# Contexts of a fused attention kernel: padded rows, blocks of 128 rows, and another order of the first transfers

## The edit

- On the host, `ctx_nat` is padded to 128 rows, and `load_context` becomes one transfer (`NAT_DMAS` 32 becomes 16).
- A new input `ctx_blocks` holds the evidence contexts of each pair of batches as 6 blocks of 128 rows of 2 x 512 numbers. A block is fetched with one transfer; the semaphore targets fall from 32 to 16.
- The start on SP: the queries of the second half of the batches are stacked after the first item's keys and have their own semaphore; context 4 follows them; contexts 5 to 7 and the modulation weights are issued in periods 0 to 2.
- The weights of `w1` come in four parts, in periods 0 to 3. The statistics buffers are rearranged for it (`STATS_SLOTS`), and DVE takes 4 contexts before its first maximum and the others in periods 0 to 3.
- POOL clears the second key buffer after `hat2` of item 0, ACT writes its ones after the values of item 0.
- In period 0, PE's `S0` and `S1` stand first. In period -1 the values stand before `MTa` and the last keys behind `MTb`.
- `GUESTS` and `BANKS` are written anew: `mods` moves from period 0 to 2, `anch` from 3 to 4; in `e0a` and `e0b` the products `w0` to `w2` with their vector steps move from the seam of two periods to `M2.6` of the first, `g2` and `o0` to `o2` with them; other steps move by a few places. At the end, `proj` of `e3a` moves from period 22 to 20, its first MLP product before the end of period 23.

```diff
-NAT_DMAS = 32
-NAT_SPLIT = 112
+NAT_DMAS = 16
...
- 'pre': {('dve', 0): 'mods:M0.1 scales:M1.4 gates:M1.5 twice:M1.5',
-         ('dve', 3): 'anch:part1',
-         ('pe', 0): 'mods:S1',
-         ('pe', 3): 'anch:PV5',
-         ('pool', 0): 'keys0:norm keys1:hat2 pads0:hat2 pads1:hat2 ones:hat2',
-         ('sp', 2): 'w1:s1.2'}}
...
+ 'pre': {('dve', 2): 'mods:part1',
+         ('dve', 3): 'scales:O gates:O twice:sum1',
+         ('dve', 4): 'anch:M2.5',
+         ('pe', 2): 'mods:PV5',
+         ('pe', 4): 'anch:S11',
...
         def load_context(sp, to, n, loaded):
 
-            sp.dma_start(to[0:NAT_SPLIT, :, :], ctx_nat[n, 0:NAT_SPLIT]).then_inc(loaded, 16)
-            sp.dma_start(to[NAT_SPLIT:CK, :, :], ctx_nat[n, NAT_SPLIT:CK]).then_inc(loaded, 16)
-
-        def stack_queries(sp, ready, stacked, parts=range(3)):
+            sp.dma_start(to, ctx_nat[n]).then_inc(loaded, 16)
+
+        def stack_queries(sp, ready, stacked, parts=range(3), halves=range(2)):
 
             for part in parts:
                 ready(sp, part)
                 for slot, (_, qpart) in enumerate(SLOTS):
                     if qpart == part:
                         rows = slot_rows(slot)
-                        for h in range(2):
+                        for h in halves:
...
+                if eng == "pe" and p == 0:
+                    order = ["S0", "S1", *[n for n in order if n not in ("S0", "S1")]]
...
-                return ev_slots[at], (ev_loaded[at], 32 * ((12 * self.h + index) // EV_SLOTS + 1))
+                return ev_slots[at], (ev_loaded[at], 16 * ((12 * self.h + index) // EV_SLOTS + 1))
...
                     kind, k, i = index // 6, index % 6 // NJ, index % NJ
-                    for t in range(2):
-                        n = HB * self.h + 2 * k + t
-                        if kind == 0:
-                            sp.dma_start(block[:, t, 0:KB], ctx_T[n][:, i * KB:(i + 1) * KB]).then_inc(into, 16)
-                        else:
-                            sp.dma_start(block[0:CK, t, :].rearrange("p (c k) -> p c k", c=4), ctx_nat[n][:, 4 * i:4 * i + 4, :])\
-                                .then_inc(into, 16)
+                    sp.dma_start(block, ctx_blocks[2 * self.h + k, NJ * kind + i]).then_inc(into, 16)
...
-            -1: {"pe": "T0:M1.2 T1:M1.6 T2:M2.0 K0:M2.3 K1:M2.7 K2:M2.7 V0:MTb V1:MTb V2:MTb",
-                "act": "T0:- T1:- T2:- k0.0:- K0:- k0.1:- K1:- k0.2:shift1 K2:shift1 V0:shift1 V1:shift1 V2:shift1"},
+            -1: {"pe": "T0:M1.2 T1:M1.6 T2:M2.0 K0:M2.3 K1:M2.7 V0:M2.7 V1:M2.7 V2:M2.7 K2:MTb",
+                "act": "T0:- T1:- T2:- k0.0:- K0:- k0.1:- K1:- V0:- V1:- V2:- k0.2:shift1 K2:shift1"},
...
+        STATS_FIRST = 4
+
+        STATS_SLOTS = {2: 3, 3: 2, 5: 3, 6: 2}
+
+        def weights_slot(k):
+            at = W_AT["L1_Wq"][0] + k * NC * D
+            return at, at + NC * D if k < 3 else W_L3
 
         def stats_buffer(n):
 
-            at = W_AT["L1_Wq"][0] + (n - 2) % 5 * NC * D
-            spare = tok[0:CK, 7:11, :].rearrange("p a k -> p (a k)")[:, 0:NC * D] if n == 6 else                 w_sb[0:CK, at:at + NC * D]
-            return spare.rearrange("p (c k) -> p c k", k=D)
+            spare = w_sb[:, slice(*weights_slot(STATS_SLOTS[n]))] if n in STATS_SLOTS else \
+                tok[:, 7:11, :].rearrange("p a k -> p (a k)")
+            return spare[:, 0:NC * D].rearrange("p (c k) -> p c k", k=D)
...
-            stack_queries(sp, queries_ready(d0), a0.qstacked, (0, 1))
+            stack_queries(sp, queries_ready(d0), a0.qstacked, (0, 1), (0,))
             sp.wait_ge(keys_cleared, 1)
             a0.run("sp", sp, -2, beside=lambda name, p: name == "s0.0" and
-                   stack_queries(sp, queries_ready(d0), a0.qstacked, (2,)))
-            for n in range(STATS_FIRST, 7):
-                load_context(sp, stats_buffer(n), n, stats_loaded[n])
-            w0, w1 = W_AT["L2_W_mod"][0], W_AT["L1_Wq"][0]
-            sp.dma_start(w_sb[:, w0:w1], weights[:, w0:w1]).then_inc(loaded_wm, 16)
-            sp.wait_ge(stats_done, STATS_AT[2] + 1)
-            load_context(sp, stats_buffer(7), 7, stats_loaded[7])
+                   stack_queries(sp, queries_ready(d0), a0.qstacked, (2,), (0,)))
+            stack_queries(sp, queries_ready(d0), later_queries, halves=(1,))
+            load_context(sp, stats_buffer(4), 4, stats_loaded[4])
             sp.wait_ge(keys_cleared, 2)
-            for p in a0.periods(-1):
+            a0.run("sp", sp, -1)
+            for p in a0.periods():
+                if p < 4:
+                    sp.wait_ge(stats_done, p + 3)
+                if p < 3:
+                    load_context(sp, stats_buffer(p + 5), p + 5, stats_loaded[p + 5])
+                if p == 1:
+                    w0, w1 = W_AT["L2_W_mod"][0], W_AT["L1_Wq"][0]
+                    sp.dma_start(w_sb[:, w0:w1], weights[:, w0:w1]).then_inc(loaded_wm, 16)
+                if p < 4:
+                    w0, w1 = weights_slot((0, 1, 3, 2)[p])
+                    if p == 2:
+                        sp.wait_ge(stats_done, 6)
+                    elif p == 3:
+                        sp.wait_ge(stats_done, 7)
+                    sp.dma_start(w_sb[:, w0:w1], weights[:, w0:w1]).then_inc(loaded_w1, 16)
...
-            for u in range(2):
-                pool.memset(kstack[:, u, :, :].bitcast(F32), 0.0).then_inc(buffers_ready, 1)
-            pool.wait_ge(buffers_ready, 2)
+            pool.memset(kstack[:, 0, :, :].bitcast(F32), 0.0).then_inc(buffers_ready, 1)
...
-            for p in a0.periods(-2):
+            a0.run("pool", pool, -2, beside=lambda name, p: name == "hat2" and
+                   pool.memset(kstack[:, 1, :, :].bitcast(F32), 0.0).then_inc(buffers_ready, 1))
+            for p in a0.periods(-1):
...
+            act.wait_ge(buffers_ready, 2)
+            fill(key_stack(1)[SHIFT_ROW:SHIFT_ROW + 2, :], bf16_ones[:, :], 1.0).then_inc(keys_cleared, 1)
...
+    rows = np.zeros((B, D, NC, D), nat.dtype)
+    rows[:, 0:CK] = nat
+    flat = nat.transpose(0, 3, 2, 1).reshape(B, D, NJ, KB).transpose(0, 2, 1, 3)
+    ctx_blocks = np.zeros((B // 2, 2 * NJ, D, 2, 4 * D), nat.dtype)
+    for t in range(2):
+        ctx_blocks[:, 0:NJ, :, t, 0:KB] = flat[t::2]
+        ctx_blocks[:, NJ:, 0:CK, t] = nat[t::2].reshape(B // 2, CK, NJ, 4 * D).transpose(0, 2, 1, 3)
```

91 lines of the change are left out of this document (46 added, 45 removed), and 183 rows, old and new, of the table GUESTS.

## The program it belongs to

```python
# x (8, 56, 128), ctx (8, 1500, 128), cond (8, 128)
# layer 0
q = ada_ln(x, cond, Wss_q) @ Wq + bq
k, v = split(ada_ln(ctx, cond, Wss_kv) @ Wkv + bkv)
x = x + attention16(q, k, v) @ Wp + bp
# layer 1
nx = layer_norm(x) * gamma + beta
weights = softmax((nx @ Wq) @ (ctx @ Wk).T * 128 ** -0.5)
evidence = weights @ (ctx @ Wv)
combined = concatenate([nx, evidence, cond])
probs = softmax(combined @ router_W + router_b)
h = silu(combined @ e_w1 + e_b1)                      # three experts
routed = sum(probs * (h @ e_w2 + e_b2))
g = sigmoid(silu(combined @ gate_w1 + gate_b1) @ gate_w2 + gate_b2)
x = x + g * (routed @ out_w + out_b)
# layers 2 and 3
x = x + gate_a * attention16_self(modulate(ln(x))) @ W_proj
x = x + attention16(ln(x) @ W_qc, [ln](ctx) @ W_kvc) @ W_cproj   # layer 3: ctx as it is
x = x + gate_m * mlp(modulate(ln(x)))
```

## The kernel as it stood

| | before |
|---|---|
| median of 3 runs | 873.31 us (870.72 to 874.67) |
| profiled execution: time | 873.29 us |
| profiled execution: span | 871.5 us |
| mean granted TensorE clock | 0.955 of 2.4 GHz |
| PE / DVE / ACT / POOL busy | 90% / 67% / 59% / 44% of the span |
| bytes moved | 106.55 MB, mean 122 GB/s |

### Its profile

One profiled execution on the slowest core, in us unless ns is written; L12 is line 12 of the kernel. 1 busy time (PEld: TensorE's weight loads), 2 busy tenths in 40 slices (PEclk: granted clock), 3 DMA queues, 4 the chain that ended last, 5 costly groups with the idle time before them and its releaser, 6 DMA issues.

```text
span 871.5 us, 23503 instructions
## 1 busy us (share of the span) xinstructions
PE 780.7 (90%) x9735; PEld 548.0 (63%) x9735; DVE 580.4 (67%) x1344; ACT 514.1 (59%) x826; POOL 386.8 (44%) x540
## 2 busy tenths in 40 slices
PE   6659999997699899967889999899999989999986
PEld 4227667765466576546657776666667666666664
DVE  7945778673288477722873777766778847777824
ACT  8435767665155567642654778565766646777552
POOL 8754767753017277620261775525332514333000
PEclk9797999999799999989996999999999989999999
DMA  8695545835614246443250553441643423543100
GB/s 216 174 245 146 151 132 171 236 92 168 168 28 127 74 108 170 131 143 110 84 155 13 144 140 90 127 127 52 174 131 98 142 74 104 162 131 101 37 3 11
DMA packets 87230, 106.55 MB, mean 122 GB/s; under 512 B 13278, under 2 KB 79838, under 8 KB 86868
## 3 DMA queue, kind: packets, MB, share of 16 engines
q1 hardware_dynamic: 83092, 103.04, 42.9%
q10 hardware_dynamic: 4032, 2.00, 0.9%
HBM read 41.17 MB, written 0.23 MB: 48 GB/s over the span
## 4 chain that ended last, share of the span: by engine, by line
PE 74%; DMA 9%; DVE 6%; ACT 4%; POOL 4%; issue 2%; SPq 1%; POOLq 0%; ACTq 0%
PE oacc_ps L692 14%; PE ring_ps L667 14%; PE score_ps L681 12%; PE ring_ps L644 7%; PE ring_ps L651 7%; DMA tok<-ctx_nat 6%; DVE max_sb L785 3%; PE ring_ps L636 2%; PE ring_ps L1042 2%; PE ring_ps L1596 2%; DMA kstack<-part_sb 2%; PE ring_ps L657 1%; POOL kstack L2103 1%; ACT prob_sb L764 1%; PE ring_ps L1072 1%
## 5 line engine op out<-in xcount | busy, mean ns | idle before, releaser
L785 DVE TENSOR_REDUCE max_sb<-ring_ps 128x1 f32<-128x500 f32 x576 | 368.8, 673 | 122.2 <-PE ring_ps L667 120.3
L764 ACT ACTIVATE prob_sb<-score_ps 125x896 f32<-125x896 f32 x288 | 256.6, 922 | 93.8 <-PE score_ps L681 91.1
L860 POOL TENSOR_TENSOR key_sb<-key_sb,part_sb 128x500 f32<-128x500 f32 x72 | 82.4, 1144 | 318.7 <-ACT key_sb L746 318.4
L667 PE MATMUL ring_ps<-kstack,qstack 128*128 128x500 bf16 x576 | 200.0, 386 | 18.5 <-DMA kstack<-part_sb 11.8
L681 PEld LDWEIGHTS score_ps<-qstack,kstack 128*128 128x128 bf16 (+1 forms) x2304 | 141.9, 103 | 39.6 <-issue 10.8
L681 PE MATMUL score_ps<-qstack,kstack 128*128 128x112 bf16 (+1 forms) x2304 | 160.3, 216 | 1.8 <-ACT prob_sb L764 1.0
L692 PE MATMUL oacc_ps<-prob_sb,val_sb 125*32 125x168 f32 (+1 forms) x3456 | 141.6, 297 | 0.5 <-ACT prob_sb L764 0.5
L692 PEld LDWEIGHTS oacc_ps<-prob_sb,val_sb 125*32 125x32 f32 x3456 | 98.4, 110 | 49.2 <-issue 21.9
L667 PEld LDWEIGHTS ring_ps<-kstack,qstack 128*128 128x128 bf16 x576 | 52.1, 99 | 79.5 <-issue 28.4
L865 POOL TENSOR_TENSOR part_sb<-key_sb,part_sb 128x500 bf16<-128x500 f32 x72 | 82.2, 1142 | 5.1
L851 POOL TENSOR_SCALAR hat_sb<-nat_sb,norm_now 125x128 f32<-125x128 f32 x184 | 80.3, 453 | 1.4
(11 more groups left out here) (266 smaller groups left out, 984.2 us busy)
## 6 DMA issues: line engine op xcount, KB each, us to landing
kstack<-part_sb SPq DMA_DIRECT2D x432, 125.0 KB, 2.4
nat_sb<-ctx_nat SPq DMA_DIRECT2D x16, 672.0 KB
qstack<-qpart_sb SPq DMA_DIRECT2D x60, 112.0 KB, 2.3
nat_sb<-ctx_T SPq DMA_DIRECT2D x8, 750.0 KB, 4.7
ev_in<-ctx_T SPq DMA_DIRECT2D x16, 250.0 KB
ev_in<-ctx_nat SPq DMA_DIRECT2D x16, 250.0 KB
w_sb<-ctx_nat SPq DMA_DIRECT2D x5, 672.0 KB
w_sb<-weights SPq DMA_DIRECT2D x1, 3076.5 KB, 10.9
```

Source lines behind the costliest of these rows:

```text
L667: last = pe.matmul(ps[:, 0:KB], queries(p, n, D), kstack[:, u, p, j * KB:(j + 1) * KB], start=True, stop=True)
L764: return act.activation(dst, score_ps[0:CK, c % 2, :, 0:HALF], ACT.Exp)
L785: return dve.tensor_reduce(max_sb[:, p, j:j + 1], ring_ps[:, self.bank[f"{i}.{name}"], 0:KB], AX.X, ALU.max)
L860: return pool.tensor_tensor(rest, rest, part_sb[:, 0, cols], ALU.subtract)
```

## Measured

Faster: a run takes 4.5% less time than it did.

| | before | after |
|---|---|---|
| median on the same chip, us | 873.99 (870.72 to 877.65, 4 runs) | 835.01 (833.55 to 835.89, 4 runs) |
| profiled execution: span, us | 871.5 | 834.1 |
| mean granted clock | 0.955 | 0.969 |
| item 0 ends at | 97.2 | 83.8 |
| last item ends at | 844.3 | 810.4 |

The ratio is 0.9551, 95% interval 0.951 to 0.9592. The forecast was 830.0; the measured time is 5 us above it. In the tables of this document a run more than 1.5% above the fastest of the same kernel counts as slow and is left out of the median, which concerns two runs of one variant.

The account below looks back on a forecast made before the run. PE was taken as the bound in most places, with gains where it stands still or runs at its lower clock. The terms -9.9 - 6.8 + 2.6 - 27 - 2.5 = -43.6 took 873.3 to 829.7, said as 830; range 812 to 850.

Parts of the forecast that it names:

- blocks: Two evidence stretches: 128-row transfers end PE's waits for contexts, gaining 14 and 13 us, sum 27, ends 14 and 31.
- start and modulation products: Start to item 0's end: S0 earlier by 9.9 us, the rest shorter by 6.8; modulation matmuls return in period 2, +2.6.
- new places, layer 2: Moved guests and banks: same work, put at 0 with ends -6 and +8 over all 6 guest stretches.
- tail: Behind the last item: the first half's last product comes about 3 us earlier; -2.5 taken, ends 0 and -3.
- 2.4 us left for ACT's copies: First evidence stretch: allowance for gaps from ACT's copies between transposes and sums, lowering the 16.4 us ceiling to 14.
- the other bound of the step: M0.0 of item 0: some 32 us if the query cast need not wait for POOL's memset, a gain of 4.
- the maxima, values and shift rows take 20 us: Item 0, from M0.0 to S0: 24 maxima, values and shift rows take 20 us, so S0 comes at 55.0.
- at 268 GB/s: Transfers at the start: 3.8 MB queued before item 1's key stacks take 14 to 16 us at this rate.
- at 48 to 51 us: Sign for the two items with evidence: their length after the change, from 62.1 and 61.0 us.
- other signs: `ctx_nat` waits under 3 us, evidence clocks above 0.95, S0 at 54 to 56, no 0.50 clock behind it, cast 3 to 4.
- rival 1: Evidence stretch finds another bound, a chain through in-order PE: half the gain lost, 843, or 848 with seam's upper end; chance 0.15.
- The third: Periods 0 to 3: 2.4 to 3.9 MB ahead of the keys on SP delay them, costing 60 us, 890; chance 0.04.

Follow-up runs that it names:

- three rows fewer: Changed kernel, but each natural evidence block fetched as one transfer of its 125 real rows instead of 128: 859.35 us, ratio 0.9785.
- early clearing: Changed kernel with POOL clearing both key buffers at the very start again, instead of the second one behind `hat2`: 832.11 us, ratio 0.948.
- the order undone: Changed kernel without the line that puts S0 and S1 first in PE's order in period 0: 834.08 us, ratio 0.9504.
- loads back: Changed kernel with modulation weights and two of four weight parts (3.1 MB) issued ahead of item 1's key stacks: 838.16 us, ratio 0.9524.
- both edits undone: Changed kernel with 3.1 MB of weights ahead of item 1's key stacks and without S0 and S1 first on PE: 838.36 us, ratio 0.9546.
- the start alone: Changed kernel with evidence transfers as before, and guests and banks from item 3 on at their former places: 870.77 us, ratio 0.9905.
- old places: Guest and bank tables of the kernel before: kept there with only evidence block transfers changed (841.35 us), or put back into the early clearing kernel (829.7 to 832.3 us).
- The four variants: Early clearing kernel with guest places all new, layers 2 and 3 old, layer 2 old, or all old from item 3: 832.11, 832.3, 830.31, 829.7 us.
- the blocks alone: Kernel before with only the evidence contexts fetched as blocks of 128 rows, one transfer each: 841.35 us, ratio 0.9578.

## Afterwards

### Why the prediction was nearly right

In sum: forecast -43.6 us, measured -37.4 of span and -39.0 of median. The time lies in the range, 0.6% above the forecast. The parts were off in both directions, and part of the closeness is that they made up for each other. The third column goes by the runs with one part alone, the last by the items of the two profiled executions, before and after.

| part | forecast | by the runs | by items, before to after |
|---|---|---|---|
| blocks | -27 | -29.8 in items 4 and 8; ratio 0.9578, -37 of 877.75 | -28.1 in items 4 to 6 and 8 to 10, with new places |
| start and modulation products | -16.7 + 2.6 = -14.1 | ratio 0.9905, -8.3 of 878.07 | -13.4 + 0.6 = -12.8 in items 0 to 3 |
| new places, layer 2 | 0 | not told apart by time | +5.3 and +1.7 in items 12 to 14 and 16 to 18 |
| tail | -2.5 | not told apart by time | -3.5 |

So the 6 us that are missing lie mostly in the places of layer 2, which the sum put at 0 with +8 as one end.

**The blocks: right in mechanism and nearly in size.** 125 rows were the cause (three rows fewer bring back 20.8 us of waits, 27.4 us in items 4 and 8, and 21 to 24 us of time, by ratios and by medians), and the waits at the sums went from 24.5 to 1.2 us. The steps of the sum hold too: 14 and 13 us were taken for the two stretches, 15.5 and 14.3 measured in the items. What it had too high was the 2.4 us left for ACT's copies: PE is busy for 15.61 of 17 and 14.86 of 15 us. The comparison of medians says -37, some 7 more than these two items. In the profiled execution 5.7 of the 32.3 us of span are item 10's clock, which differs from execution to execution; whether quick blocks make such falls rarer, these runs don't settle.

**The start: right in place, short in size.** M0.0 of item 0 was put at 34.9 and came at 34.67, because the cast waited for the memset as forecast. Without the memset there it came at 31.35, where the other bound of the step had about 32. The step "the maxima, values and shift rows take 20 us" was mis-sized: 22.3 us from M0.0 to S0, 22.8 with early clearing. Some 2 us of it lie between M0.0 and the last of the maxima, 16.2 us after and 14.2 before; what sets them wasn't taken apart. The clock of 0.50 in that stretch doesn't: with the order undone it is at 0.50 for 3 us less, and the last maxima come at the same time to 0.02 us. S0 at 56.96 was 2.0 us late by it, outside the 54 to 56 that the prediction gave as a sign. From S0 to the end of item 0 it takes 26.8 us, not 25.5, at a clock of 1.00 and with 2.8 us of PE idle, where the ordinary items that were the model have 0.2 to 0.8. Item 0 thus ended 13.4 us early instead of 16.7.

One edit counted with the gain wasn't needed for it: S0 ahead of M0.0. Undone alone it moved nothing. The queue was the cause, though 3.1 MB of weights put back ahead of the stacks bring back only 2.5 us of M0.0's lateness. The rate of the step was off as well: "at 268 GB/s" came from one stretch of the kernel before, and with the weights ahead the DMA engines move 408 GB/s at the same full share (48 to 54 us, loads back). Of the 9.4 us by which item 0 still ends sooner with both edits undone than in the kernel before, the modulation products at the low clock were 5.24; the rest wasn't taken apart.

**Modulation products at 2.6 us: nearly right.** Item 2 grew by 2.8 us with the clock at 1.00. The text counted their duration and not what may come behind them, but that was 0.6 us in the five traces that show it with the anchor products in item 4. With the anchor products left at the end of item 3, items 2 and 3 grew by 4.6 and 6.1 us. That is a part of why the start alone is worth 8.3 us and not the 13 by which item 0 ends sooner; the rest of the difference isn't taken apart. In the kernel before the modulation products stood where the clock was low anyway.

**Evidence items "at 48 to 51 us": wrong.** They were 63.2 and 59.7, since the new places put 10.75 and 7.1 us more PE work there (58.98 against 48.23, 55.21 against 48.11). With the old places they were 46.6 and 46.7. The prediction knew of the move and left it out of this sign. Of the other signs, the waits before the sums under 3 us and the clocks of 0.97 and 1.00 held, and so did the clock behind S0; the cast took 4.81 us where 3 to 4 was said.

**New places at 0, ends -6 and +8: inside the ends, but not 0.** The four variants lie within 3 us of each other in time. In the two profiled executions items 12 to 14 lose 5.3 us, and PE is busy there for 97.8 instead of 93.5 us at clock 0.93 instead of 0.98. By the medians of the seven traces with either places 2.4 of it recur; the rest is luck, since the execution before is the quickest of its group there. **The tail: 3.5 us** for 2.5 forecast, in the two profiled executions; part of it is the clock, 1.00 instead of 0.94.

**Sums that don't come out.** Three numbers of the prediction don't follow from its own terms: the named better ends give 816.9 and not 815, rival 1 with the seam's upper end of +8 gives 851 and not 848, which is outside the range that it is said to lie in, and without the wait for the memset, with M0.0 of item 0 at 32 instead of 34.9, the sum is 826.8 and not 828. None of them touches the forecast.

**The rivals.** The third (the queue fills again) didn't come: items 1 to 3 took 79.0 us, 2.8 of them for the modulation products, against 78.4 before, of which some 2.2 (the prediction's estimate) were for the anchor products that have left. The first (another bound inside the evidence) is excluded by the windows of the blocks alone.

### What to carry to other kernels

Look at the row count of every transfer whose landing somebody waits for: padding 125 rows to 128 was worth 4% here, while splitting or joining transfers was worth nothing that the times show. Compare a moved group of small products item by item over several kernels' traces, since one pair of traces mixes its price with the clock's chance (5.3 us where 2.4 recur), and don't put a large POOL memset where DVE has casts to make. A new order on the waiting engine only pays while the operand is late; remove the queue ahead of the operand first. The best version found is the changed kernel with both key buffers cleared at the start: 832.1 us, or 829.7 to 832.3 with old places, which can't be told from it.

### What the hardware showed that was not expected

- The granted clock of the same products differs from execution to execution in stretches of small products: 1.00 or 0.65 over 14 us, 35.1 or 41.2 us for one item of the same work. One profile of each kernel therefore can't price an edit at such a place.
- Which DVE instructions wait for a POOL memset depends on their kind. The cast did (0.39 became 4.81 us), and so did a tensor_scalar (0.20 became 0.59), though a memset has only an output, and both of them read a single tensor; the twelve statistics instructions beside a memset took 2.41 us, and 2.42 without one.
- A full DMA share doesn't fix the rate. At a share of 1.01 the engines moved 268 GB/s in the kernel before and 408 GB/s with the weights ahead of the stacks. At 268 GB/s 3.1 MB would be 11.6 us of transfers, at 408 they are 7.6. They are issued from 45.1 us on and the stacks from 50.8, and the stacks landed 4 to 5 us later than without them. Two windows, from 48 to 54 us, of the kernel before and with the loads back:

```profile
48.00:54.00 6.00, 3.43 (x10) 0.94 (x8) 5.35 (x9) 2.49 (x4) 3.80 (x4) 1.00 1.02 265
48.00:54.00 6.00, 4.73 (x24) 2.53 (x23) 5.27 (x9) 3.01 (x6) 2.47 (x3) 1.00 1.01 408
```
